# Row-by-row stores for one tile in 40 instead of one in 64, issued from ScalarE's and SyncE's queues, in the sort stage of a graph attention layer

### What does this kernel compute?

```python
qkv = x @ qkv_w + qkv_b                      # q, k (32 each) and v (64) of each node
s, t = edge_index                            # E = 412500
qe = q[s] * scale + (edge_attr @ q_rpe_w + q_rpe_b)
ke = k[t] + (edge_attr @ k_rpe_w + k_rpe_b)
ve = v[t] + (edge_attr @ v_rpe_w + v_rpe_b)
compat = einsum('ehd,ehd->eh', qe, ke)
m = segment_max(compat, s)
ex = exp(compat - m[s])
attn = ex / (segment_sum(ex, s)[s] + 1e-16)
out = segment_sum(ve * attn, s)
x = layernorm(x + out)
```

### Which lines change?

The body of the sort stage's loops grows from 32 to 40 units, and its unrolled head from 32 to 80. In each body the last tile of units 0, 10, 20 and 30 is stored row by row, without the first two of the first body: 78 tiles in place of 50. ScalarE issues the first 80 rows of each, eight per unit over ten units, and SyncE the other 48, twelve per pair step over four pair steps; the rows of one tile count on one semaphore per issuer. `held`, `offset` and `offset_row` have four buffers in place of two. ScalarE's eight rows of a step stand at three places now: three behind the offsets, three behind the one-hots (`lo_turned`, `dst_turned`) and two behind the records' copy. SyncE keeps four registers of windows, read every four steps, in place of sixteen. The parts left out pass these indices on to the VectorE steps that make the offsets, to GpSimd's `send` and to the loops' ends.

```diff
@@ -78,18 +78,18 @@
...
 
-BODY = 32
-APART = BODY // 2
-SINGLE = (0, APART)
-N_SINGLE = 2 * (NCH // BODY)
-BY_ACT, BY_SP = 128, 0
+BODY = 40
+SINGLE = (0, 10, 20, 30)
+FIRST_SINGLE = 2
+SINGLE_UNITS = [BODY * b + first for b in range(NCH // BODY) for i, first in enumerate(SINGLE) if len(SINGLE) * b + i >= FIRST_SINGLE]
+BY_ACT, BY_SP = 80, 48
 ACT_ROWS = 8
-SP_ROWS = 16
-STAGE, FETCH, SP_FROM = 6, 7, 8
-ACT_FROM = 9
+SP_ROWS = 12
+STAGE, FETCH, SP_FROM = 6, 8, 10
+ACT_FROM = 10
+WINDOWS = 4
 ROW_BYTES = ROW * 4
-assert NCH % BODY == NU and APART % NU == 0 and BY_ACT + BY_SP == P
-assert BY_ACT // ACT_ROWS <= APART and BY_SP // SP_ROWS <= APART // PU
+assert NCH % BODY == NU and BODY % NU == 0 and BY_ACT + BY_SP == P and BY_ACT % ACT_ROWS == 0 and BY_SP % SP_ROWS == 0
 assert SMAX + SX + P <= CE and WP * WG == NCH and NCH % NU == 0 and WG % PU == 0 and NB % (2 * XG) == 0 and NT % 32 == 0
@@ -557,11 +557,11 @@
...
         qk = [sb(f"qk{i}", [P, CT, DH]) for i in range(NS)]
-        held = [sb(f"held{i}", [P, ROW]) for i in range(2)]
+        held = [sb(f"held{i}", [P, ROW]) for i in range(len(SINGLE))]
         thirteen = sb("thirteen", [P, 1], I32)
-        offset = [sb(f"offset{i}", [P, 1], I32) for i in range(2)]
-        offset_row = [sb(f"offset_row{i}", [1, P], I32) for i in range(2)]
-        offset_dram = nc.dram_tensor("offset_dram", (2, P), I32, kind="Internal").ap()
+        offset = [sb(f"offset{i}", [P, 1], I32) for i in range(len(SINGLE))]
+        offset_row = [sb(f"offset_row{i}", [1, P], I32) for i in range(len(SINGLE))]
+        offset_dram = nc.dram_tensor("offset_dram", (len(SINGLE), P), I32, kind="Internal").ap()
         rec_bytes = rec_dram.rearrange("r f -> (r f)").unsqueeze(0).bitcast(U8)
@@ -595,19 +595,19 @@
...
             sem(n) for n in ("scaled_13", "offset_made", "staged", "rowed", "act_passed", "sp_passed"))
-        act_rows_out = [[sem(f"act_rows_out{i}{k}") for k in range(2)] for i in range(2)]
-        sp_rows_out = [[sem(f"sp_rows_out{i}{k}") for k in range(2)] for i in range(2)]
+        act_rows_out = [sem(f"act_rows_out{i}") for i in range(len(SINGLE))]
+        sp_rows_out = [sem(f"sp_rows_out{i}") for i in range(len(SINGLE))]
         LOADS = {False: 16 * 3, True: 16 * 2}
...
         PART = NB // PARTS
-        sent = [sum(u * CT + m < REAL_TILES for u in range(c, NCH, NU) for m in range(CT)) - (N_SINGLE if c == 0 else 0) for c in range(NU)]
+        sent = [sum(u * CT + m < REAL_TILES for u in range(c, NCH, NU) for m in range(CT)) - sum(u % NU == c for u in SINGLE_UNITS) for c in range(NU)]
         UNITS = {False: 0, True: NCH}
...
 
-        UNROLLED = max(BODY, 4 * NU)
+        UNROLLED = 2 * BODY
         TURNS = BODY // NU
@@ -625,38 +625,37 @@
...
             with eng.Fori(UNROLLED // BODY, NCH // BODY) as it:
-                for k in range(APART):
-                    step(APART * it + k, k % NPS, TURNS * it + k // NPS, k, it)
+                for k in range(BODY // PU):
+                    step(BODY // PU * it + k, k % NPS, TURNS * it + k // NPS, k, it)
             for q in range(NP - NPS, NP):
...
 
-        def single_in(k, it, size, back):
-
-            for i, first in enumerate((0, size // 2)):
-                if (first + back) % size == k:
-                    body = it - (first + back) // size
-                    n = 2 * body + i
-                    if isinstance(n, int) and not 0 <= n < N_SINGLE:
+        def single_in(k, it, per_step, back):
+            size = BODY // per_step
+            for i, first in enumerate(SINGLE):
+                at = first // per_step + back
+                if at % size == k:
+                    body = it - at // size
+                    if isinstance(body, int) and BODY * body + first not in SINGLE_UNITS:
                         return None
-                    return i, n, body
+                    return i, len(SINGLE) * body + (i - FIRST_SINGLE), BODY * body + first, body - (i < FIRST_SINGLE)
             return None
 
-        def rows_landed(eng, i, specials):
-            for by, outs in ((BY_ACT, act_rows_out[i]), (BY_SP, sp_rows_out[i])):
-                for landed in outs if by else ():
-                    eng.wait_ge(landed, 16 * (by // 2) * specials)
-
         def all_rows_landed(eng):
-            for i in range(2):
-                rows_landed(eng, i, N_SINGLE // 2)
+            for i, first in enumerate(SINGLE):
+                singles = sum(u % BODY == first for u in SINGLE_UNITS)
+                eng.wait_ge(act_rows_out[i], 16 * BY_ACT * singles)
+                eng.wait_ge(sp_rows_out[i], 16 * BY_SP * singles)
 
...
             eng.dma_start(rec_bytes[0:1, bass.ds(at, ROW_BYTES)],
-                          held[i][row:row + 1, :].bitcast(U8)).then_inc(landed[row % 2], 16)
+                          held[i][row:row + 1, :].bitcast(U8)).then_inc(landed, 16)
 
@@ -689,41 +688,43 @@
...
                 sp.dma_start(dst_i[:, :], dst_tiles).then_inc(dst_in, 16)
-            windows = [sp.alloc_register(f"window{general}{k}") for k in range(APART)]
+            windows = [sp.alloc_register(f"window{general}{k}") for k in range(WINDOWS)]
             rows = [sp.alloc_register(f"sp_row{general}{k}") for k in range(SP_ROWS)]
 
-            def stage(i, n, body):
+            def stage(i, n, unit, earlier):
                 sp.wait_ge(offset_made, n + 1)
                 sp.sem_inc(sp_passed, 1)
-                sp.wait_ge(totalled, APART * n + 1)
+                sp.wait_ge(totalled, unit + 1)
                 sp.sem_inc(sp_passed, 1)
-                if not (isinstance(body, int) and body < 1):
-                    rows_landed(sp, i, body)
-                sp.dma_start(held[i][:, :], recs[0][:, CT - 1, 0:ROW]).then_inc(staged, 16)
+                if not (isinstance(earlier, int) and earlier < 1):
+                    sp.wait_ge(act_rows_out[i], 16 * BY_ACT * earlier)
+                    sp.sem_inc(sp_passed, 1)
+                    sp.wait_ge(sp_rows_out[i], 16 * BY_SP * earlier)
+                sp.dma_start(held[i][:, :], recs[SINGLE[i] % NU][:, CT - 1, 0:ROW]).then_inc(staged, 16)
                 sp.dma_start(offset_dram[i].rearrange("(p a) -> p a", a=1), offset[i][:, :]).then_inc(staged, 16)
...
 
-            def rows_out(i, n, k):
-                if k == 0:
+            def rows_out(i, n, part):
+                if part == 0:
                     sp.wait_ge(rowed, 16 * n + 16)
                     sp.sem_inc(sp_passed, 1)
-                first = BY_ACT + SP_ROWS * k
+                first = BY_ACT + SP_ROWS * part
                 sp.load(rows, offset_row[i][0:1, first:first + SP_ROWS])
...
             def singles(k, it):
-                for k_out in range(BY_SP // SP_ROWS):
-                    found = single_in(k, it, APART, SP_FROM + k_out)
+                for part in range(BY_SP // SP_ROWS):
+                    found = single_in(k, it, PU, SP_FROM + part)
                     if found:
-                        rows_out(found[0], found[1], k_out)
-                found = single_in(k, it, APART, STAGE)
+                        rows_out(*found[0:2], part)
+                found = single_in(k, it, PU, STAGE)
                 if found:
                     stage(*found)
-                found = single_in(k, it, APART, FETCH)
+                found = single_in(k, it, PU, FETCH)
                 if found:
@@ -741,9 +742,9 @@
...
                     else:
-                        if k == 0:
-                            sp.load(windows, win_row[0:1, bass.ds(APART * it, APART)])
-                        w = sp.snap(windows[k], min_val=0, max_val=NN - WIN)
+                        if k % WINDOWS == 0:
+                            sp.load(windows, win_row[0:1, bass.ds(BODY // PU * it + k, WINDOWS)])
+                        w = sp.snap(windows[k % WINDOWS], min_val=0, max_val=NN - WIN)
                     sp.dma_start(w_in[j][0:WIN, 0:KV], kv_dram[bass.ds(w, WIN), :]).then_inc(loaded[j], 16)
@@ -754,12 +755,12 @@
...
                             rows_part_out(sp, part)
-                    singles(*in_body(q, APART, k, it))
+                    singles(*in_body(q, BODY // PU, k, it))
 
...
             if not general:
-                for q in range(NP, NP + APART):
-                    singles(*in_body(q, APART, None, None))
+                for q in range(NP, NP + BODY // PU):
+                    singles(*in_body(q, BODY // PU, None, None))
 
...
@@ -985,12 +986,15 @@
...
                     k, it = in_body(u, BODY, k, it)
-                    if j == 0:
-                        singles = sum(first < k for first in SINGLE)
-                        act.wait_ge(scattered[j], 16 * (CT * TURNS - 2) * it + 16 * (CT * (k // NU) - singles))
-                        act.wait_ge(staged, 64 * it + 32 * singles)
+                    mine = [i for i, first in enumerate(SINGLE) if first % NU == j]
+                    if isinstance(it, int):
```

(30 more changed lines are left out.)

### What does the profiler show before the change?

How to read it: one execution, slowest core, us unless ns; L and a number is a source line. 1 busy time by engine, 2 the same in 40 slices (tenths; PEclk the granted TensorE clock), 3 DMA queues, 4 the chain that set the end, 5 groups by cost and what they waited for, 6 DMA issues and landing times. The chain is left out here.

```text
span 4741.4 us, 99348 instructions
## 1 busy us (share of the span) xinstructions
PE 3922.8 (83%) x18881; PEld 3525.4 (74%) x18881; DVE 3956.2 (83%) x17378; ACT 2852.3 (60%) x5384; POOL 3504.5 (74%) x3616
## 2 busy tenths in 40 slices
PE   7788888788888887888888888888888888679987
PEld 6787777777777777777777777777777777557765
DVE  7898888788878887888888888888888888679998
ACT  3566666566666665666666666666666666435556
POOL 1677777777777777777777777777777777768887
PEclk6555555555555555555555555555555555589999
DMA  7544444334444443434444444444343444689997
GB/s 196 145 142 138 132 133 140 128 134 134 134 134 134 134 134 127 141 127 138 130 134 134 134 134 133 134 132 134 128 139 130 133 134 135 130 350 385 365 351 257
DMA packets 345350, 765.93 MB, mean 162 GB/s; under 512 B 165682, under 2 KB 223987, under 8 KB 331695
## 3 DMA queue, kind: packets, MB, share of 16 engines
q1 hardware_dynamic: 210105, 387.89, 26.6%
q0 software_dynamic: 121920, 370.75, 22.2%
q10 hardware_dynamic: 12800, 2.69, 0.4%
HBM read 570.57 MB, written 187.77 MB: 160 GB/s over the span
## 5 line engine op out<-in xcount | busy, mean ns | idle before, releaser
L784 POOL DMA_INDIRECT rec_dram<-recs,place_i x3173 | 3043.1, 959 | 1001.7 <-issue 932.9
L971 PE MATMUL ps_feat<-w_in,edge_in 83*128 83x128 f32 x6464 | 1613.1, 431 | 262.5 <-ACT recs L994 252.0
L971 PEld LDWEIGHTS ps_feat<-w_in,edge_in 83*128 83x128 f32 x6464 | 1451.2, 329 | 305.9 <-ACT recs L994 209.1
L953 PE MATMUL ps_look<-free_rec,lo_hotT 128*128 128x98 f32 x6464 | 1610.1, 431 | 3.5 <-ACT lo_hotT L1016 2.7
L826 DVE SCALAR_TENSOR_TENSOR matches<-ids_b,digit,ps_const 128x128 bf16<-128x128 int16 (+3 forms) x3232 | 1568.2, 539 | 0.0
L953 PEld LDWEIGHTS ps_look<-free_rec,lo_hotT 128*128 128x128 f32 x6464 | 1473.9, 333 | 4.0 <-ACT lo_hotT L1016 2.9
L994 ACT ACTIVATE recs<-ps_feat 128x512 f32<-128x512 f32 x808 | 482.4, 597 | 579.9 <-DMA rec_dram<-recs,place_i 334.5
L943 PE MATMUL ps_cnt<-hi_hot,lo_hot 128*128 128x98 bf16 x3232 | 410.7, 278 | 414.6 <-ACT free_rec L1067 357.2
L943 PEld LDWEIGHTS ps_cnt<-hi_hot,lo_hot 128*128 128x128 bf16 x3232 | 240.9, 128 | 646.8 <-ACT free_rec L1067 584.1
L836 DVE CUSTOM_DVE_ANT_0 picked<-hi_hot,ps_look 128x98 f32<-128x98 bf16 x3232 | 628.6, 249 | 53.8 <-issue 50.4
L847 DVE SCALAR_TENSOR_TENSOR place_i<-first,rank 128x4 int32<-128x4 f32 x808 | 129.7, 160 | 628.9 <-ACT recs L994 617.8
(11 more groups left out here) (193 smaller groups left out, 2490.5 us busy)
## 6 DMA issues: line engine op xcount, KB each, us to landing
ids_b<-id_dram SPq DMA_DIRECT2D x404, 768.0 KB
rec_dram<-held ACTq DMA_DIRECT2D x6400, 0.4 KB
rec_dram<-recs,place_i POOLq DMA_INDIRECT x3173
edge_in<-in_attr SPq DMA_DIRECT2D x404, 72.0 KB
w_in<-kv_dram SPq DMA_DIRECT2D x404, 24.0 KB
qx_dram<-qx SPq DMA_DIRECT2D x7, 679.0 KB, 16.1
kv_dram<-kvt SPq DMA_DIRECT2D x14, 336.0 KB, 3.8
xt<-in_xT SPq DMA_DIRECT2D x14, 224.0 KB, 3.8
```

What stands on the lines that cost most here:

```text
L784: pool.indirect_dma_start(rec_dram[:, :], bass.IndirectOffsetOnAxis(place_i[j][:, m:m + 1], 0), recs[j][:, m, 0:ROW], None).then_inc(scatt ...
L953: last = nc.tensor.matmul(ps_look[j % NS][:, m, 0:NB], lo_hotT[jp % 2][:, edges_of(j, m)], free_rec[j % 2][:, :], start=True, stop=True)
L971: last = nc.tensor.matmul(ps_feat[j % 2][:, m, :], edge_in[jp][0:K_ROWS, tile], w_in[jp][0:K_ROWS, :], start=True, stop=True)
```

### What were the times without the change?

| | before |
|---|---|
| time, median of 3 runs | 4746.77 us (4742.97 to 4750.65) |
| profiled execution, its own time | 4743.15 us |
| span of its profile | 4741.4 us |
| PE busy | 3922.8 us (83%) |
| DVE busy | 3956.2 us (83%) |
| ACT busy | 2852.3 us (60%), 5384 instructions |
| POOL busy | 3504.5 us (74%), 3616 instructions |
| granted TensorE clock, 300 to 3900 us | 0.50 |
| row stores from ScalarE | 6400 |
| scatters from GpSimd | 3173 |

### Did it help?

Change in run time: +14.9%.

| | before | after |
|---|---|---|
| time, median | 4745.11 us (4 runs, 4742.97 to 4750.65) | 5453.63 us (4 runs, 5447.74 to 5457.25) |
| ratio to before, 95% interval | | 1.149 [1.147, 1.151] |
| span of the profile | 4741.4 us | 5446.0 us |
| scatters from GpSimd | 3173 | 3145 |
| row stores from ScalarE / SyncE | 6400 / 0 | 6240 / 3744 |

A forecast was written before the change was run, and what follows sets the result against it. The prediction took GpSimd's scatters to bound the sort stage: 4747 us less 35 us for 28 fewer scatters gives 4712 us, plus 1 us for the longer tail of rows, 4713 us, range 4702 to 4733 us.

The forecast's parts named there:

- The step that failed: SyncE's pair step in the sort stage: its work fits within the 9.86 us of two units.
- The term: SyncE's pair step with twelve rows, three loads and register reads: estimated at 6 to 7 us.
- GpSimd was to be the bound: Sort stage: GpSimd's new unit of 4.93 us stays over the 4.49 us between ScalarE's copies of the records.
- The half microsecond of slack per unit: Sort stage before the change: GpSimd needs 4.98 us a unit, ScalarE's copies 4.49 us, leaving about half a microsecond.
- 28 fewer scatters: GpSimd in the sort stage: 28 fewer tiles at 1.264 us each take the whole 35 us off.
- twelve rows on SyncE: SyncE in four of five pair steps: twelve row stores at ScalarE's 0.36 us a row, 4.3 us.
- the split into 3, 3 and 2: ScalarE's eight rows per step: moving two behind the records brings the copy forward within slack; counted as nothing.
- The slower outcome: SyncE's rows cost three times as much, pair steps exceed 9.86 us, loads start late; about 4840 us, chance 0.05.

### Why was the prediction wrong?

The prediction said 4713 us, 34 us faster, in a range of 4702 to 4733 us; measured were 5453.63 us, a ratio of 1.149 [1.147, 1.151].

**The main cause.** ScalarE waits for the row offsets of each tile that is stored row by row. SyncE fetches them from DRAM eight of its steps of two units behind the tile, in a step that can begin only when the features of the unit nine behind the tile's are computed; ScalarE reads the offsets at the head of its step ten units behind. That leaves SyncE 4.0 us of lead (this and what follows in medians of 71 tiles in the middle of the stage), and it loses 2.6 us of them, since in 60 of the 71 its queue comes to this step straight from the row stores of the step before. In the step it has three loads, a read of registers and twelve row stores of the tile before to issue ahead of the fetch, 8.1 us in all, and the offsets reach ScalarE 4.8 us later still. In one such place, at 1593 us of the trace, ScalarE stood 11.35 us, of which 4.59 us were the twelve stores; the waits for the offsets came to 872.6 us in 68 pieces, from 15.2 us in 5 before the change. With the fetch one step of SyncE earlier and ScalarE's first read two units later, and nothing else changed, the kernel took 4717.47 us, ratio 0.9954 [0.9937, 0.997] to the kernel before: 736 us less than the kernel after, more than the whole loss.

**The step that failed** is the one that let only SyncE's issue time count. The prediction put SyncE's step at 6 to 7 us against the 9.86 us of two units, found that it fits, and took that as proof that nobody waits for SyncE. The term was too small: the four steps that store a tile's rows took 7.6, 9.4, 10.5 and 8.3 us (medians), and the third, whose stores come right behind the copies of a tile, was over 9.86 us in 45 of 71 cases. The total does fit even so: five steps of SyncE add up to some 39.5 us of the 49.3 that ten units were to take, and with the two constants moved, the same 3744 stores run in the same queue and the kernel is faster than before. What has to be compared is when a result is ready and when it is first read. The diff moved the fetch by two units and ScalarE's first read by one, put 4.6 us of stores ahead of the fetch in its step, and let the step before it run late; the prediction has no wait for the fetch at all. Moving the fetch ahead of those stores in its step alone gave 5195.57 us, 258 us back (one run); the fetch one step of SyncE earlier alone gave 4970.73 us, ScalarE two units later alone 4841.62 us.

The Trainium skill has the rule in its page "DMA: Bandwidth & Descriptors", section "Rules for kernel authors": issue the DMA early, do compute, and wait on its semaphore late. This case agrees: with four units more between fetch and first read the waits went from 68 to one.

**How a wait in one engine becomes the kernel's time.** GpSimd was to be the bound at 40 x 3.9 x 1.264 = 197 us for 40 units. While ScalarE waited it did not copy the table of free places (`free_rec`), so TensorE could not count and GpSimd got no records: in the place at 1593 us the three stood 11.35, 11.00 and 8.04 us, one behind the other. This comes up to four times in 40 units. TensorE's turns of the loop in the kernel after come at 1007.35, 1241.72, 1475.39 and 1713.35 us, 235 us apart. An estimate from these: 38 us more for each of 20 times 40 units are about 760 us; against the forecast 741 us were lost. The half microsecond of slack per unit that the prediction relied on is 10 x (4.93 - 4.49) = 4.4 us in the ten units between two such tiles, and the wait was 12.8 us.

**What was right.** GpSimd bounds the stage where nobody holds it up, 28 fewer scatters are worth about their 1.264 us each (35 us; measured 24 to 29 us in the two kernels without the wait), twelve rows on SyncE take 4.6 us in three of four steps (4.3 us were forecast), and the split into 3, 3 and 2 costs nothing: with 4 and 4 the kernel was 36 us slower, in the kernel with ScalarE two units later.

**The slower outcome was named for the wrong reason.** It was that rows on SyncE cost three times as much, so that its steps are over 9.86 us and hold up the loads of all engines, at 4840 us. In the kernel after one step of rows in four did take long: 7.4 us for twelve rows in the median of 71, up to 11.5 us, 10.29 us at 1582.82 us in the trace. But in the fast kernel with both constants moved these stores take as long (median 7.5 us, up to 13.1), behind the copies of the next tile, and the time is within 5 us of the forecast. So the slow stores by themselves cost nothing that shows; in the kernel after they make the fetch later still, and how much of the loss that is stays open. From the timeline of the fast kernel, SyncE's queue:

```profile
1566.38 0.53 SPq L703 DMA_DIRECT2D held<-recs  x1
1566.97 0.58 SPq L704 DMA_DIRECT2D offset_dram<-offset  x1
...
1571.00 6.77 SPq L657 DMA_DIRECT2D rec_dram<-held  x12
1577.91 0.24 SPq L708 DMA_DIRECT2D offset_row<-offset_dram  x1
```

**The remainder was misread once.** With ScalarE two units later 130 us were left over the forecast, and TensorE's stall of 7 us at its loop's turn looked like them. Giving TensorE its old body of 32 removed the stall and no time (4839.98 against 4841.62 us). Moving the fetch as well removed the remainder, with the old body (4713.12 us) and with the new (4717.47 us). Part of the waits had been booked to VectorE's `matches` (194.1 us) or to nothing: the reader of a wait view must look at where the engine stands, not only at the name behind the arrow.

Not tried: the kernel before with its fetch moved and no rows on SyncE, which would show whether the later fetch alone would have been hidden behind GpSimd; and the kernel after with the slow stores taken away from the step ahead of the fetch, which would show their own share of the loss.

### What carries over to other kernels?

When a change moves a stage of a software pipeline, write down for each hand-over when the producer's step can begin, what stands ahead of it in its queue, and when the consumer first asks; a queue with time to spare on average still delivers late, the more so when one of its steps is long. An engine that reads a fetched value at the head of its step blocks all that stands behind it, so give such a fetch more lead than looks needed: here two units of lead took back 483 or 612 us, four took back 736 us. Add up the slack between two such waits and compare it with the wait: here it was 4.4 us against 12.8 us.

### What did the runs show of the hardware that was not expected?

- Twelve row stores of 416 bytes took 4.5 to 5.0 us on SyncE in three of four steps of the kernel after, but 4.6 to 11.5 us, in the median 7.4, in those behind the copies of a tile to `held` and of its offsets to DRAM. ScalarE's three stores beside those that took 10.29 us took 2.90 us for the usual 1.2. Why was not tried.
- A fetch of 512 bytes let ScalarE go on 2.5 us after its issue in one place of the kernel after, where SyncE issued nothing behind it for 8 us, and 4.8 us in the median of 71. With ScalarE two units later it took 7.65 us in one place (issued at 1572.84, ScalarE on at 1580.49), with SyncE's loads issued right behind it, and with the fetch ahead of the twelve stores of its step 8.3 us in the median. That what is issued behind a fetch slows it is argued, not shown.
- TensorE stood 5.8 to 8.9 us at the turn of a body of 40 units, in the kernel after and in that with ScalarE two units later; with TensorE's body of 32 in the latter it stood at most 0.9 us there. Of the page's DMA queues (packets, MB, share), one of instruction loads in the kernel with ScalarE two units later, and in the same with TensorE's body of 32:

```profile
q8 instruction: 198, 3.24, 0.3%
```

```profile
q8 instruction: 36, 0.59, 0.0%
```

(198 - 36) / 18 turns = 9 packets a turn. The Trainium skill, page "Runtime: NRT & Kernel Launch", section "Instruction fetch mechanics", says that a taken branch to a target outside the current window forces a fetch before execution goes on; the stall at the turn of the body of 40 agrees with it. The body of 32 branches back at each turn too and shows no such stall.
